# A two-layer gated attention kernel: reordered first loads, a fold with shared copies, and another home for the low parts of h

### Which function is being tuned?

```python
# layer 0 attention (x is keys and queries, the context is added to the keys)
ln = layernorm(latents, ln_l_g, ln_l_b)
q = ln @ W_q
kv = jnp.concatenate([xn @ W_kv, ln @ W_kv], axis=1)
qn = rmsnorm(q, q_gamma) * SCALE
kn = rmsnorm(k, k_gamma)
...
# layer 0 feed-forward
h = jnp.square(jax.nn.relu(jnp.einsum('bsd,fd->bsf', x, W_fc)))
y = jnp.einsum('bsf,df->bsd', h, W_proj)
...
# layer 1 cross attention
q = (query @ Wq + bq).reshape(b, sq, N_HEAD, KEY_DIM)
k = (key @ Wk + bk).reshape(b, key.shape[1], N_HEAD, KEY_DIM)
v = (value @ Wv + bv).reshape(b, value.shape[1], N_HEAD, VALUE_DIM)
scores = jnp.einsum('bqhd,bkhd->bhqk', q, k) / TEMP
out = jnp.einsum('bhqk,bkhd->bqhd', attn, v).reshape(b, sq, N_HEAD * VALUE_DIM)
out = out @ Wo + bo + residual
```

### What does the change do?

The loads at the start come in another order, and the 55 warming transposes (32 before) stand at the head of TensorE's program; the statistics of the rows are worked out group by group, those of the second batch in the first attention; lnT has two buffers. In the fold ScalarE copies the query weights and values, and one half of the bias rows; the bias products come ahead of the products with the query weights, between which the value products and the turned feed-forward weights stand. hTL lies above the other tiles, beside `squares`, and the wait for the copies of vw at the head of VectorE's feed-forward part is gone. Some scratch tiles of cross attention take the addresses of hTL.

```diff
-    lnT = sb(att, "lnT", [P, KC, GN])
+    lnT = sb(att, "lnT", [P, 2, KC, GN])
     sq = sb(att, "sq", [P, 2, 2 * D])
     proj_buffers = ExitStack()
     qk2 = sb(proj_buffers, "qk2", [P, 2, 2 * H0, 2, E0])
+    rows = sb(proj_buffers, "rows", [VEC_ROWS, P])
     proj_buffers.close()
...
-    low_buffers.enter_context(nc.sbuf_tensor("keys_rest", [P, FC * B * 2 * C - FC * D], F32))
-    hTL = sb(low_buffers, "hTL", [P, FC, GN], F32R)
...
+    hTL = sb(above, "hTL", [P, FC, GN], F32R)
     squares = sb(above, "squares", [P, 2, GN])
...
+    after_ffn = ExitStack()
+    pc = sb(after_ffn, "pc", [P, 2, HK])
+    resid = sb(after_ffn, "resid", [P, 2, D])
+    x3 = sb(after_ffn, "x3", [P, 2, D])
+    mx1 = sb(after_ffn, "mx1", [P, 2, H1])
+    sum1 = sb(after_ffn, "sum1", [P, 2, H1])
+    mv3 = sb(after_ffn, "mv3", [P, 2, 2])
+    st3 = sb(after_ffn, "st3", [P, 2, 6])
+    rs3 = sb(after_ffn, "rs3", [P, 2])
+    zbo = sb(after_ffn, "zbo", [P, 2, D])
+    after_ffn.close()
+    above.enter_context(nc.sbuf_tensor("ffn_above", [P, FC * GN + 2 * GN], F32))
...
+        statistics(dve, own, 0)
+        own.add(aggregate(dve, 0))
         own.wait()
         dve.tensor_scalar(rs[:, 0, 0:GT], meanvar[:, 0:GT, 1], LN_EPS, None, ALU.add).then_inc(root_in, 1)
+        statistics(dve, own, 1)
         dve.wait_ge(root_out, 1)
         normalized_twice(dve, own, meanvar[:, 0:GT, 1], rs[:, 0, 0:GT], rs[:, 1, 0:GT])
+        aggregate(dve, 1).then_inc(stats_ready, 1)
         dve.wait_ge(root_out, 2)
         own.add(dve.tensor_tensor(rstd[:, 0:GT], rs[:, 0, 0:GT], rs[:, 1, 0:GT], ALU.mult))
         own.wait()
         normalize(dve, 0, 0)
-        for g in range(1, NG):
-            statistics(g)
-            aggregate(g)
...
+    def pool_rows_root(pool, own, at, to, count):
+
+        pool.wait_ge(stats_ready, count)
...
-            eng.wait_ge(rstd_ready, 2)
+            eng.wait_ge(rstd_ready, 3 if b > 0 else u)
...
+            if b == 0 and i == 0:
+                normalize(dve, 0, 1)
+            if b == 0 and i == 1:
+                ctx_statistics(dve, own)
...
+        if unit(b, u) >= 2:
+            act.wait_ge(v_done, ITEMS * ((unit(b, u) - 2) // UNITS) + min(GT * ((unit(b, u) - 2) % UNITS) + GT, ITEMS))
...
-            if i == 3:
-                scale_rows(act, b, 1)
-            if i == 7:
-                scale_rows(act, b, 2)
...
+            if i == 2 or i == 6:
+                scale_rows(act, b, 1 + i // GT)
+
+    def pool_project(pool, b, own):
         for i in range(ITEMS):
             p = i % 2
             item = b * ITEMS + i
...
                 .then_inc(rms_mean, 1)
             pool.wait_ge(rms_mean, item + 1)
             pool.tensor_tensor(rrms[:, p, :], rms2[:, p, :], minus_half[:, 0:2 * H0], ALU.pow).then_inc(rrms_ready, 1)
-            if i == 0 or i == GT:
-                normalize(pool, b, 1 + i // GT)
+            if b == 0 and i == 2:
+                pool_ctx_root(pool, own)
+            if i == GT:
+                normalize(pool, b, 2)
...
+            pool_rows_root(pool, own, NT // B, NT, 3)
             normalize(pool, b + 1, 0)
+            normalize(pool, b + 1, 1)
...
-    AWAKE_START, AWAKE_LAST, AWAKE_ROUTE = 32, 30, 48
+    AWAKE_START, AWAKE_LAST, AWAKE_ROUTE = 55, 30, 48
...
         if b == 0:
-            pe.wait_ge(x_in[0], 16)
-            keep_awake(pe, 7, AWAKE_START)
             turn_rows(pe, b, 0)
+            pe.wait_ge(rows_in, 16 * ROW_LOADS)
+            pe.transpose(PS[:, 2, 0:VEC_ROWS], rows[:], ident[0:VEC_ROWS, 0:VEC_ROWS]).then_inc(rows_turned, 1)
...
-            if i == 3 or i == 7:
+            if i == 2 or i == 6:
                 turn_rows(pe, b, 1 + i // GT)
...
             low_part(m + 1, 2)
             if m == -2:
                 row_max(m + 2, 2)
+                if b == 0:
+                    statistics(dve, own, 2)
+                    aggregate(dve, 2)
                 shared_max(m + 2, 1)
             else:
                 shared_max(m + 2, 1)
...
             low_part(m + 1, 3)
             add_out(m, 0)
             row_max(m + 2, 3)
+            if b == 0 and m == -2:
+                statistics(dve, own, 3)
+                aggregate(dve, 3).then_inc(stats_ready, 1)
             low_part(m + 1, 4)
             add_out(m, 1)
             low_part(m + 1, 5)
...
                 last = pe.transpose(PS[:, k0, (k * B + b) * P:(k * B + b) * P + P], ctxn[:, b, k * P:k * P + P], ident[:])
         bank.filled(last)
         for c2 in range(0, FC, 2):
-            k0 = bank.to_fill()
+            k0 = vw_bank.to_fill()
             for c in range(2):
                 for k in range(KC):
                     at = (c * KC + k) * P
                     last = pe.transpose(PS[:, k0, at:at + P], wq1[:, k, (c2 + c) * P:(c2 + c) * P + P], ident[:])
-            bank.filled(last)
+            vw_bank.filled(last)
         pe.wait_ge(fold_read, 1)
-        for w in (wk1, wv1):
-            for c in range(FC):
-                k0 = bank.to_fill()
+        for c in range(FC):
+            for w, ring in ((wk1, bank), (wv1, vw_bank)):
+                k0 = ring.to_fill()
                 for k in range(KC):
                     last = pe.matmul(PS[:, k0, 0:B * C], w[:, k, c * P:c * P + P],
                                      ctxT[:, k, :, :].rearrange("p b c -> p (b c)"), start=k == 0, stop=k == KC - 1)
-                bank.filled(last)
+                ring.filled(last)
+
         def values_times_wo(b, h):
             k0, c, lo = vw_bank.to_fill(), h // 2, slice(h % 2 * E0, h % 2 * E0 + E0)
             vw_bank.filled(pe.matmul(PS[0:C, k0, 0:D], valsT[lo, c, b, :], wo1[lo, c, :], start=True, stop=True))
 
+        keys_of = lambda c: keysT[:, c, :, :, :].rearrange("p b a c -> p (b a c)")
         pe.wait_ge(zeroed, 3)
+        for c in range(FC):
+            k0 = bank.to_fill()
+            pe.wait_ge(fold_read, FOLD_KEYS + c + 1)
+            bank.filled(pe.matmul(PS[0:33, k0, 0:2 * B * C], bqz[:, c, :], keys_of(c), start=True, stop=True))
+        pe.wait_ge(vwo_read, VWO_VALUES)
         pe.wait_ge(fold_read, FOLD_KW)
-        for h in range(H1):
-            values_times_wo(0, h)
-        keys_of = lambda c: keysT[:, c, :, :, :].rearrange("p b a c -> p (b a c)")
+        bank.narrow(LAST_BANKS)
         for c in range(FC):
             for k in range(KC):
                 k0 = bank.to_fill()
                 bank.filled(pe.matmul(PS[:, k0, 0:2 * B * C], wqT[:, c, k * P:k * P + P], keys_of(c), start=True, stop=True))
-        for c in range(FC):
-            k0 = bank.to_fill()
-            bank.filled(pe.matmul(PS[0:33, k0, 0:2 * B * C], bqz[:, c, :], keys_of(c), start=True, stop=True))
-        pe.wait_ge(fold_read, FOLD_WFC)
-        ffn_turn(pe, 0)
-        bank.narrow(LAST_BANKS)
-        pe.wait_ge(ffn_in, 32)
-        for k in range(KC):
-            for c4 in range(0, FC, 4):
+                values_times_wo(0, KC * c + k)
+            if c % 2 == 1:
+                k, c4 = c // 4, c // 2 % 2 * 4
+                pe.wait_ge(ffn_in, 32)
                 k0 = bank.to_fill()
-                for c in range(4):
-                    last = pe.transpose(PS[:, k0, c * P:c * P + P], wfc[:, c4 + c, k * P:k * P + P], ident[:])
+                for i in range(4):
+                    last = pe.transpose(PS[:, k0, i * P:i * P + P], wfc[:, c4 + i, k * P:k * P + P], ident[:])
                 bank.filled(last)
+            if c == FFN_TURN:
+                ffn_turn(pe, 0)
         for c2 in range(0, FC, 2):
             k0 = bank.to_fill()
             for c in range(2):
...
             k0 = vw_bank.to_read()
             vw_bank.read(act.activation(vwn[:, h, :], PS[0:C, k0, 0:D], ACT.Copy))
 
-        for h in range(H1):
-            copy_values(0, h)
-        for i in range(FC * KC):
-            c, k, item = i // KC, i % KC, FOLD_KW + i
+        for c2 in range(0, FC, 2):
+            k0 = vw_bank.to_read()
+            vw_bank.read(act.activation(wqT[:, c2:c2 + 2, :], PS[:, k0, :].rearrange("p (c n) -> p c n", c=2), ACT.Copy))
+        for c in range(FC):
+            k0 = vw_bank.to_read()
+            vw_bank.read(act.activation(valsT[:, c, :, :], PS[:, k0, 0:B * C].rearrange("p (b c) -> p b c", b=B),
+                                        ACT.Identity, bias=bv1[:, c:c + 1]))
+        act.wait_ge(kc_zeroed, 1)
+        for c in range(FC):
+            cols, item = slice(2 * C * c, 2 * C * c + 2 * C), FOLD_BIAS + c
             act.wait_ge(fold_done, item + 1)
-            product = PS[:, FOLD_BANKS[item % len(FOLD_BANKS)], 0:2 * B * C].rearrange("p (b n) -> p b n", b=B)
-            act.activation(kwH[:, k, :, 2 * C * c:2 * C * c + 2 * C], product, ACT.Copy).then_inc(kw_high, 1)
-        ffn_copy_turned(act, 0)
-        for i in range(KC * 2):
-            k, c4, item = i // 2, i % 2 * 4, FOLD_WFC + i
-            act.wait_ge(fold_done, item + 1)
```

(128 more changed lines are left out.)

27 lines of the change are left out of this document (9 added, 18 removed).

### Where does the old version spend its time?

The page is one execution under the profiler, slowest core; times in us unless marked ns, Lnnn a source line. Parts: engine busy times, 40 slices in busy tenths (PEclk is TensorE's granted clock), DMA queues, the critical chain, the costliest instruction groups (busy, mean ns, idle before and its releaser), DMA issues.

```text
span 973.8 us, 14784 instructions
## 1 busy us (share of the span) xinstructions
PE 839.3 (86%) x4805; PEld 698.3 (72%) x4806; DVE 603.9 (62%) x1275; ACT 398.8 (41%) x815; POOL 223.8 (23%) x324
## 2 busy tenths in 40 slices
PE   4777999988689999967899979999997059999996
PEld 3456888755578886644788858888886059999996
DVE  4565888747468887573677668899984403333332
ACT  1555667636456765234455523333331002222321
POOL 3771000035300000200001113555453521111111
PEclk9997999999779999989899989999999579999999
DMA  9100000000000000611000073000000264554540
GB/s 290 38 1 0 1 2 1 1 1 1 1 1 1 1 1 1 224 42 52 18 0 0 1 243 103 1 0 1 1 1 1 93 234 144 174 195 166 181 141 8
DMA packets 31624, 57.54 MB, mean 59 GB/s; under 512 B 3285, under 2 KB 22517, under 8 KB 31445
## 3 DMA queue, kind: packets, MB, share of 16 engines
q1 hardware_dynamic: 28339, 49.41, 15.6%
q0 software_dynamic: 2640, 7.30, 2.1%
q10 hardware_dynamic: 594, 0.19, 0.1%
HBM read 47.06 MB, written 8.21 MB: 57 GB/s over the span
## 4 chain that ended last, share of the span: by engine, by line
PE 63%; DVE 17%; issue 6%; ACT 5%; POOL 5%; DMA 2%; SPq 1%; DVEq 0%; ACTq 0%; POOLq 0%
PE PS L1867 9%; PE PS L700 8%; PE PS L1878 8%; PE PS L744 6%; PE PS L1152 4%; PE PS L1286 4%; PE PS L757 3%; PE PS L758 3%; PE PS L1306 2%; PE PS L732 2%; PE PS L575 2%; DVE sum L1394 2%; DVE mx L1386 2%; POOL sorted L1735 2%; PE PS L1297 1%
## 5 line engine op out<-in xcount | busy, mean ns | idle before, releaser
L831 DVE TENSOR_TENSOR PL<-PS,PH 128x512 fp32r<-128x512 f32 x144 | 97.9, 687 | 39.7 <-ACT PH L900 39.2
L900 ACT ACTIVATE PH<-PS 128x512 fp32r<-128x512 f32 x144 | 84.4, 595 | 58.8 <-PE PS L744 57.7
L744 PE MATMUL PS<-ident,prob 128*128 128x128 f32 (+1 forms) x576 | 92.9, 286 | 4.2 <-DVE PL L831 4.0
L891 ACT ACTIVATE prob<-PS,nmax 128x1101 f32<-128x1101 f32 x64 | 75.5, 1180 | 44.8 <-DVE nmax L816 29.4
L1867 PEld LDWEIGHTS PS<-xeT,w 128*128 128x128 f32 x736 | 87.2, 195 | 3.5 <-issue 1.3
L1867 PE MATMUL PS<-xeT,w 128*128 128x128 f32 x736 | 87.6, 278 | 1.9 <-ACT xeT L1827 1.9
L744 PEld LDWEIGHTS PS<-ident,prob 128*128 128x128 f32 (+1 forms) x576 | 66.9, 145 | 28.8 <-DVE PL L831 21.5
L700 PE MATMUL PS<-KH,QS 128*128 128x78 f32 (+1 forms) x182 | 75.1, 413 | 13.8 <-ACT prob L891 12.9
L1878 PE MATMUL PS<-w,hT 128*128 x368 | 83.1, 379 | 0.0
L1878 PEld LDWEIGHTS PS<-w,hT 128*128 128x128 f32 x368 | 68.2, 190 | 8.4
L1306 PE MATMUL PS<-vw,pcT 128*128 128x256 f32 (+1 forms) x320 | 72.9, 383 | 1.2 <-ACT pcT L1496 1.2
(11 more groups left out here) (265 smaller groups left out, 1865.2 us busy)
## 6 DMA issues: line engine op xcount, KB each, us to landing
w<-in_L_ffn_W SPq DMA_DIRECT2D x31, 1024.0 KB, 5.4
xe<-sorted SPq DMA_DIRECT2D x23, 130.0 KB, 2.1
XR<-in_x SPq DMA_DIRECT2D x4, 512.0 KB, 9.1
sorted<-fill POOLq DMA_DIRECT2D x1, 1560.0 KB, 12.4
sorted<-fill POOLq DMA_DIRECT2D x1, 1430.0 KB, 9.3
vw<-vwn SPq DMA_DIRECT2D x14, 77.0 KB
wk<-in_L_xattn_Wk SPq DMA_DIRECT2D x1, 1024.0 KB, 8.7
wv<-in_L_xattn_Wv SPq DMA_DIRECT2D x1, 1024.0 KB, 10.9
```

What stands on the lines that cost most here:

```text
L744: last = pe.transpose(PS[0:key_rows(j), bank_of(m, j), s * P:s * P + P], prob[:, m % 2, s, j * P:j * P + key_rows(j)], ident[:])
L831: dve.tensor_tensor(PL[0:r, at, :], PS[0:r, bank_of(m, j), :], PH[0:r, at, :].bitcast(F32), ALU.subtract) \
L891: act.activation(prob[:, m % 2, s, :], PSf[:, at:at + KEYS], ACT.Exp, bias=nmax[:, m % 2, s:s + 1], accum_out=lsum[:, m % 3, s:s + 1]).the ...
L900: act.activation(PH[0:r, at, :], PS[0:r, bank_of(m, j), :], ACT.Copy).then_inc(tile_high, 1)
```

### What were the times without the change?

| | |
|---|---|
| median of 3 runs | 976.95 us (976.56 to 977.26) |
| profiled execution's own time | 975.6 us |
| its span in the profile | 973.8 us |
| TensorE busy | 839.3 us, 86% |
| VectorE busy | 603.9 us, 62% |
| ScalarE busy | 398.8 us, 41% |
| GpSimd busy | 223.8 us, 23% |
| mean granted TensorE clock | 0.944 of full speed |

### Faster or slower?

Change in run time: -2.9%.

The changed kernel takes 948.43 us (median of 4 executions, 946.41 to 949.90) against 977.11 us before (median of 4, 976.56 to 980.17): a ratio of 0.9706, 95% interval 0.9679 to 0.9734. The profiled execution took 948.84 us, its span is 947.1 us. TensorE is busy 844.4 us of it (839.3 before), at a mean granted clock of 0.939 (0.944 before). The two spans differ by 26.7 us and the two medians by 28.7, since the profiled execution of the kernel before, at 975.6 us, was 1.5 us faster than its median and that of the changed kernel 0.4 us slower.

What follows compares the result with a forecast made beforehand. The prediction took the order of small waits around TensorE, in four places, as the bound. Its terms, 4 + 10 + 8 + 8 - 5 = 25 us, gave 952 us, range 944 to 962.

Steps and rivals of the forecast that it cites:

- Start: TensorE's start: with warming moved ahead of the row loads, first query products at about 17.5 us, not 21.58; 4 us.
- Projection: Projections of both batches: GpSimd's 4.84 us normalizing moved off the roots, two homes for lnT; 5 us per batch.
- Fold: Fold, 422 to 441 us: shared copies and value products between query-weight products fill most of 8.6 idle us; 8 us.
- The forecast's way to a slower kernel: Bank ring of three makes the fold 15 us slower, ramp and clock take the rest; 982 us; slower 0.03.
- Feed-forward part: Feed-forward part: hTL off vwn ends VectorE's 14.1 us wait for vw copies and TensorE's 8.0 us for relu; 8 us.
- Given back: Losses: statistics of groups 2 and 3 in the first attention's ramp, perhaps 2 us; less clock for denser TensorE, 3 us.

### Why was the prediction right, and where it was wrong?

The change made the kernel 28.7 us faster (977.1 to 948.4 us, ratio 0.9706); 952 us was forecast, 25 us less. The main cause is what it named: TensorE stood for other engines or for loads at the start, in the projections, in the fold and at the head of the feed-forward part, and the change takes most of these waits away; put back one at a time, TensorE's old start cost 3.5 us of the kernel's time, GpSimd's block in the projections 6.6, the old fold 5.6 and the wait of the feed-forward part 9.1. The sizes were off in each, and one loss wasn't seen.

- **Start, forecast 4 us, was 7.3.** TensorE warmed itself only after the parameter rows had come, and then turned the first group; the first query products began at 21.58 us and now begin at 14.27. With TensorE's old order put back in the changed kernel they began at 17.20, and the kernel took 951.9 us. So with the new loads in place TensorE's order is worth 2.9 us of start (3.5 us of the time). The other 4.4 us come with the loads, which the sum had no term for: the rows are there at 9.4 us, not at 12.5, and the 32 warming transposes took 5.05 us in place of 6.33.
- **Projection, forecast 10 us for both batches, was 13.2** (7.3 and 5.9 by the lead of the changed kernel's trace). GpSimd's 4.84 us of normalizing between two root calculations held the next tile back. With that block put back in both batches the kernel took 955.0 us, 6.6 more, of which the trace gives 3.9 us to the first batch and 2.7 to the second. The other half is left for the second buffer of lnT, the earlier turning and the earlier roots together, which weren't tried apart. The mechanism was right, the size too small.
- **Fold, forecast 8 us, was 6.3.** With the old fold put back alone the kernel took 954.0 us, 5.6 more, and its fold lasted 56.4 us as before, in place of 50.1. The sum took 8.6 idle us of TensorE and left 0.6 of them for new stalls of the bank rings. The idle time went as forecast: over the fold it fell from 10.5 to 2.5 us. But the stalls were larger, and they lie inside TensorE's busy time. The matmuls of values and of keys with query weights took 14.7 us one block after the other, in the kernel before and again with the old fold put back; in turn they take 20.5, at the same clock of 1.00, while the values' weight loads wait 5.0 us in all for ScalarE's copies out of three banks. Part of these 5.8 us came back with the clock, which was 0.94 over the fold and is 1.00. The forecast's way to a slower kernel, such a ring costing the fold 15 us, so had a real mechanism, but the fold was still 6.3 us shorter.
- **Feed-forward part, forecast 8 us, was 10.2.** VectorE waited 14.1 us for the copies of vw, because the low parts of h lay on the tile that these copies read, and TensorE stood 8.0 us. With that wait put back alone the kernel took 957.5 us, 9.1 more, and TensorE stood 8.1 us. The 2.2 us above the wait are slower work beside it: up to the first product with wproj TensorE was busy 15.15 us at a mean clock of 0.78 before, and 12.96 us at 1.00 now; with the wait put back the clock was 0.50 at 442 to 446 us, right behind the stall.
- **Given back, forecast 5 us, was 10.5, and not where it was looked for.** Of the 10.5 us, 6.4 are the new wait of the next point, 2.8 lie at the start of the first attention, and 0.4 and 0.9 us weren't explained. The prediction gave 2 us to the statistics that now lie in the first attention, and 3 us to a denser TensorE that is granted less clock. The statistics cost nothing that could be measured: with them moved out of the attention the kernel took 949.4 us, and at the same mean clock of 0.59 the stretch took 19.7 us with statistics in one trace and 19.7 without in another. It took 17.6 us in the kernel before, at a mean clock of 0.79, and 20.4 in the changed kernel at 0.50. So 2.8 us did go with the clock, but where TensorE has gaps, not where it is dense: in the fuller fold the clock rose from 0.92 and 0.69 to 1.00, and that 0.69 had been read beside a TensorE busy 5.38 of 8 us, behind 11 us in which it was busy 5.06. Over the whole kernel the clock was 0.931 to 0.944 in the fifteen executions of the kernel before for which it was recorded and 0.939 to 0.947 in the four of the changed one, so the denser TensorE wasn't granted less. The second attention, which never has statistics, took 17.6 or about 20 us at the same place, in kernels that are alike up to there, so the low clock isn't bound to this change.
- **The step that failed: a new wait of GpSimd, 6.4 us, was not in the sum.** The prediction said that with hTL elsewhere the wait simply goes. But hTL now shares its addresses with cross attention's tile zbo, and so GpSimd has to wait for the last use of hTL before it writes zbo. In GpSimd's program this wait stands ahead of the root of the second tile: VectorE waits 8.8 us for that root, with the last spikes and the low part of the first tile behind it, and TensorE waits 7.3 us at the first scores, 0.9 before. With zbo in a home of its own TensorE's wait was 0.9 us again, the 6.4 us were back, and the kernel took 940.3 us, 8.2 less than the changed kernel. By the spans it is 9.4 us, of which 2.5 came behind the start of the scores and aren't explained. The Trainium skill, "PSUM — Partial Sum Buffer", section "Engine vs sequencer instructions", says that GpSimd's queue is strictly first in, first out; the trace agrees: a root of 0.57 us stood behind a wait of 7.63 us for another tile.

The forecast came near the measured time because the gains were larger than said by 7.0 us net (37.0 in place of 30) and the losses by 5.5 (10.5 in place of 5, of which 6.4 are GpSimd's wait); with 0.2 us that belong to no term, 26.7 us remain by the spans where 25 were forecast. That the two errors nearly cancel is luck: with the unseen wait taken away the kernel took 940.3 us, below the forecast's range of 944 to 962.

### What carries over to other kernels?

When a tile moves onto another's addresses, list the waits that the move takes away and those that it adds, and for each added wait read what stands behind it in that engine's program, not when its own result is needed. A slow engine with short, urgent work (roots of 1.66 us) should not get a long block (4.84 us) between two of them, even if it is idle on average. After each change take the lead over the old trace at every stage boundary: the boundaries where it shrinks are the places to look next, and here the larger of two, 6.4 us, was won back with two lines. And a share of busy time can hold waits: where two kinds of product are put in turn on small rings of banks, compare the start-to-start times with those of the plain blocks.

### What did the hardware show beyond what was expected?

- At the start of the second attention the mean clock was 0.79 or 0.58, in kernels that are the same up to that point, and the stretch took 17.6 or 20.1 us. Such a step of 2.5 us is nearly as large as what TensorE's order brought at the start. The Trainium skill, "TensorE: Matmul & The Clock Gate", "Part 1: The HAM clock gate", says the gate has two levels, 1.2 and 2.4 GHz; the traces agree: with the wait for vw put back, windows of 1 us behind the stall read 0.50 from 442 to 447 us, 0.51 in the next, and 1.00 from 448 us on.
- GpSimd needed 4.84 us for four tiles of 128x256 that VectorE normalized in 1.37 us, 3.5 times as long.
- The same 128x128 transposes of the warming took 6.33 us for 32 in the kernel before, 5.05 us for 32 with the new loads, and 8.28 us for 55 at the head of the program (8.0 to 9.0 in the other traces with these 55), at a granted clock of 1.00 in windows over each of the three; what sets the pace wasn't tried.
